# TensorE multiplies of the identity by a table, put ahead of waits outside the four layers' attention

**Profiler page.** How to read it: one execution, slowest core, us unless ns; L and a number is a source line. 1 busy time by engine, 2 the same in 40 slices (tenths; PEclk the granted TensorE clock), 3 DMA queues, 4 the chain that set the end, 5 groups by cost and what they waited for, 6 DMA issues and landing times. The chain is left out here.

```text
span 4514.8 us, 70500 instructions
## 1 busy us (share of the span) xinstructions
PE 4015.5 (89%) x23856; PEld 2483.2 (55%) x23856; DVE 2675.4 (59%) x7163; ACT 1998.7 (44%) x5804; POOL 860.4 (19%) x972
## 2 busy tenths in 40 slices
PE   6887799999999988889968877999999999888898
PEld 4644445655555555555646444565555555555555
DVE  3677566666666644654346775666666666456543
ACT  1732435555445434663227214454554444346632
POOL 2145221122221200000021452211122212000000
PEclk7999999999999998999969999999999999999999
DMA  2000000000000010010010000000000000100000
GB/s 68 24 16 1 16 7 16 22 16 22 16 22 1 25 54 19 7 57 8 1 57 5 16 1 16 7 16 22 16 22 16 22 2 24 54 20 34 30 8 10
DMA packets 15847, 91.84 MB, mean 20 GB/s; under 512 B 2176, under 2 KB 8064, under 8 KB 12032
## 3 DMA queue, kind: packets, MB, share of 16 engines
q1 hardware_dynamic: 15488, 87.27, 5.3%
HBM read 86.22 MB, written 1.05 MB: 19 GB/s over the span
## 5 line engine op out<-in xcount | busy, mean ns | idle before, releaser
L559 PE MATMUL ps_O<-wide,V 128*64 128x256 f32 (+4 forms) x5152 | 596.5, 394 | 1.9 <-ACT wide L583 1.8
L628 ACT ACTIVATE EX<-NB,neg 128x154 f32<-128x154 f32 (+3 forms) x640 | 350.2, 551 | 399.4 <-DVE neg L653 399.2
L601 POOL COPY RX<-recips 128x256 f32<-128x256 f32 (+2 forms) x356 | 156.8, 440 | 1822.9 <-DVE recips L668 1757.2
L679 DVE TENSOR_TENSOR QT<-ps_O,RS 128x512 f32<-128x512 f32 x212 | 146.6, 692 | 444.3 <-PE ps_O L559 444.3
L510 PE MATMUL ps_S<-KT,QT 64*128 64x154 f32 (+7 forms) x1936 | 368.0, 463 | 31.8 <-issue 21.5
L583 ACT ACTIVATE wide<-ps_P 128x512 f32<-128x512 f32 (+2 forms) x648 | 367.6, 569 | 60.9 <-PE ps_P L541 60.8
L394 POOL TENSOR_TENSOR small<-small 128x4 f32<-128x4 f32 x112 | 113.5, 1013 | 1467.8 <-DVE small L379 955.1
L541 PE MATMUL ps_P<-consts,EX 128*128 128x128 f32 (+1 forms) x2148 | 317.3, 281 | 80.0 <-ACT wide L583 41.5
L559 PEld LDWEIGHTS ps_O<-wide,V 128*64 128x64 f32 (+4 forms) x5152 | 266.9, 127 | 194.5 <-issue 110.7
L510 PE MATMUL ps_OUT<-KT,QT 64*128 64x154 f32 (+5 forms) x968 | 336.0, 441 | 0.4 <-ACT EX L628 0.4
L585 DVE COPY wide<-ps_P 128x512 f32<-128x512 f32 (+4 forms) x404 | 259.3, 643 | 117.9 <-PE ps_P L541 117.5
(11 more groups left out here) (345 smaller groups left out, 8154.1 us busy)
## 6 DMA issues: line engine op xcount, KB each, us to landing
weights<-in_w_dram SPq DMA_DIRECT2D x10, 1664.0 KB, 6.8
weights<-in_w_dram SPq DMA_DIRECT2D x2, 6148.0 KB, 17.5
weights<-in_w5next_dram SPq DMA_DIRECT2D x6, 1664.0 KB, 6.8
weights<-in_w_dram SPq DMA_DIRECT2D x2, 4200.0 KB, 13.0
weights<-in_reltab_dram SPq DMA_DIRECT2D x2, 4096.0 KB, 12.3
weights<-in_w_dram SPq DMA_DIRECT2D x8, 640.0 KB, 3.9
weights<-in_w_dram SPq DMA_DIRECT2D x5, 832.0 KB, 4.4
weights<-in_w_dram SPq DMA_DIRECT2D x2, 2050.0 KB, 8.0
```

The source lines that it names most:

```text
L559: ins = pe.matmul(O1[self.slot * j:self.slot * (j + 1), q0 * P:(q0 + self.nq) * P], self.value(c * self.hpc + j, kc), self.probs(rd, j)[:, ...
L601: pool.tensor_copy(RX[:, q0 * P:(q0 + self.nq) * P].rearrange("p (n s) -> p n s", s=self.slot), of.unsqueeze(2).broadcast_to([P, self.nq * ...
L628: ins = act.activation(ex[:, a * N:(a + 1) * N], src, ACT.Exp, bias=neg[:, at:at + 1], scale=-1.0 if self.added else 1.0, accum_out=sums[: ...
L679: dve.tensor_tensor(self.out_chunk(c), O1[:, :], RS[:, c % 2, :], ALU.mult).then_inc(r.av_sb, 1)
```

**Timings so far.**

| | us |
|---|---|
| median of 3 runs | 4514.73 |
| profiled execution, its time | 4516.42 |
| its span | 4514.8 |
| PE busy | 4015.5 (89%) |
| DVE busy | 2675.4 (59%) |
| ACT busy | 1998.7 (44%) |
| POOL busy | 860.4 (19%) |
| mean granted TensorE clock | 0.955 of full speed |

**Task.**

```python
x = _layernorm(x + _L0_attn_ref(x, ...))           # linear attention, elu+1 features, and an MLP
x = _layernorm(x + _L0_xattn_ref(x, ctx_1024, ctx_1024, ...))
x = _layernorm(x + _L0_ffn_ref(x, ...))            # attention with 5 experts in its projections
x = _layernorm(x + _L1_attn_ref(x, ...))           # state-space scan
x = _layernorm(x + _L1_xattn_ref(x, ctx_1024, mask_BxS_bf1, ...))  # four layers: self, cross, MLP
x = _layernorm(x + _L1_ffn_ref(x, ...))            # 4 experts
x = _layernorm(x + _L2_attn_ref(x, ...))
x = _layernorm(x + _L2_xattn_ref(x, ctx_1024, ctx_1024, ...))      # sigmoid attention
x = _layernorm(x + _L2_ffn_ref(x, ...))            # 8 experts by LoRA
x = _layernorm(x + _L3_attn_ref(x, ...))           # causal, relative bias
x = _layernorm(x + _L3_xattn_ref(x, ctx_1024, ctx_1024, mask_BxS2_if1, ...))
x = _layernorm(x + _L3_ffn_ref(x, ...))            # 8 gated experts
```

**Change tried.** A helper `idle` issues n matmuls of the identity by the 512 columns of the cosine table into a given bank, with no semaphore of its own. Calls to it are placed in `Load` and in nine of the steps, mostly just ahead of a wait. What these matmuls write is overwritten by the next product that starts in the bank.

```diff
--- before.py
+++ after.py
@@ -365,6 +365,11 @@
                     eng.scalar_tensor_tensor(dst, src, args[0], args[1], ALU.mult, ALU.mult).then_inc(done, 1)
                 elif kind == "row":
                     eng.tensor_tensor(dst, src, args[0], args[1]).then_inc(done, 1)
+
+        def idle(pe, bank, n=1):
+
+            for _ in range(n):
+                pe.matmul(bank[:, :], ident, K("cos"), start=True, stop=True)
 
         st, mv, ve = small[:, 0:24], small[:, 24:32], small[:, 32:36]
 
@@ -858,6 +863,7 @@
                 pass
 
             def pe(self, pe):
+                idle(pe, S[0], 9)
                 self.nxt.pe_head(pe)
 
             def act(self, act):
@@ -948,6 +954,9 @@
                         t = c - 4
                         ins = pe.matmul(RING[c % 4][:, :], self.kT[:, t * P:(t + 1) * P], w("proj"), start=True, stop=True)
                     ins.then_inc(r.hid, 1)
+                for n in range(4, 8):
+                    pe.wait_ge(r.ready, n)
+                    idle(pe, S[0])
                 pe.wait_ge(r.ready, 8)
                 pe.wait_ge(r.ones, 1)
                 for c in range(4):
@@ -956,12 +965,14 @@
                                         self.vv[:, t, 4 * c:4 * c + 4, :], start=(t == 0), stop=(t == NT - 1))
                 ins.then_inc(r.part, 1)
                 self.nxt.pe_head(pe)
+                idle(pe, S[0])
                 pe.wait_ge(r.part_used, 1)
                 for t in range(NT):
                     for c in range(4):
                         ins = pe.matmul(S[t % 2][:, (t // 2) * 144 + c * 36:(t // 2) * 144 + (c + 1) * 36],
                                         self.qf[:, c, t * P:(t + 1) * P], self.kvb[:, c, :, :], start=True, stop=True)
                 ins.then_inc(r.av, 1)
+                idle(pe, PP[0], 2)
                 for t in range(NT):
                     pe.wait_ge(r.normed, t + 1)
                     ins = pe.transpose(TB[:, t * P:(t + 1) * P], L.XN[:, t, :], ident)
@@ -1045,6 +1056,7 @@
                 self.weights(pe)
                 pe.wait_ge(self.r.xT, 1)
                 mlp_pe(pe, self.r, self.w, self.L.XT, self.prev.took)
+                idle(pe, S[0], 2)
                 self.nxt.pe_head(pe)
 
             def act(self, act):
@@ -1235,6 +1247,8 @@
                     t = g // 3
                     ws = self.wsrc[g % 3].rearrange("p (h e d) -> p h e d", h=self.H, e=E)
                     for e in range(E):
+                        if n == 4:
+                            idle(pe, TB, 3)
                         if n >= 4:
                             pe.wait_ge(r.part_used, n - 3)
                         pe.matmul(HOLD[n % 4][:, :], L.XT[:, t * P:(t + 1) * P], ws[:, :, e, :],
@@ -1242,6 +1256,7 @@
                         n += 1
                         if e == 2 and g >= 2 and (g - 2) % 3 < 2:
                             self.turn(pe, g - 2)
+                idle(pe, TB)
                 self.turn(pe, G - 2)
                 self.nxt.pe_head(pe)
                 pe.wait_ge(r.attnT_sb, 2 * NT)
@@ -1249,6 +1264,9 @@
                 self.att.pe(pe, r, [(r.ready, G)], lambda i: self.turn_back(pe, i), valued=[(self.nxt.r.xT, 1)])
                 self.turn_back(pe, self.att.steps)
                 turned = [S, PP]
+                for n in range(NT + 1, 2 * NT + 1):
+                    pe.wait_ge(r.normed, n)
+                    idle(pe, S[1])
                 for t in range(NT):
                     if t < 2:
                         pe.wait_ge(r.normed, 2 * NT + t + 1)
@@ -1410,6 +1428,7 @@
                 self.weights(pe)
                 pe.wait_ge(r.xT, 1)
                 pe_table(pe, r, self.tab)
+                idle(pe, ps["O0"])
                 pe.wait_ge(r.evac_act, 1)
                 pe.wait_ge(r.evac_dve, 1)
                 for m in range(2):
@@ -1417,10 +1436,12 @@
                         ins = pe.matmul(S[m][0:16, :], w("ab")[:, 32 * c + 16 * m:32 * c + 16 * m + 16],
                                         QT[:, c, :], start=(c == 0), stop=(c == 1))
                 ins.then_inc(r.hid, 1)
+                idle(pe, ps["O0"], 2)
                 pe.wait_ge(r.hid_dve, 1)
                 for c in range(2):
                     ins = pe.matmul(PP[c][:, :], w("c")[0:16, c * P:(c + 1) * P], self.states, start=True, stop=True)
                 ins.then_inc(r.part, 1)
+                idle(pe, ps["O0"])
                 pe.wait_ge(r.part_used, 2)
                 self.prev.took(pe)
                 for t in range(NT):
@@ -1638,6 +1659,7 @@
             def pe(self, pe):
                 r, w, L, E = self.r, self.w, self.L, self.E
                 self.weights(pe)
+                idle(pe, RING[2])
                 pe.wait_ge(r.xT, 1)
                 self.prev.took(pe)
                 for t in range(NT):
@@ -1650,6 +1672,8 @@
                         for c in range(4):
                             for m in range(2 if self.swiglu else 1):
                                 src = w("w3") if m else w("w1")
+                                if self.swiglu and n == 12:
+                                    idle(pe, S[1], 3)
                                 if n >= 4:
                                     pe.wait_ge(r.part_used, n - 3)
                                 pe.matmul(RING[n % 4][:, :], src[:, e * 512 + c * P:e * 512 + (c + 1) * P],
@@ -1962,6 +1990,7 @@
                 ins.then_inc(r.part, 1)
                 for c in range(4):
                     pe.matmul(RING[c][:, :], w("wi")[:, c * P:(c + 1) * P], L.XT[:, :], start=True, stop=False)
+                idle(pe, S[1], 2)
                 for s in range(2):
                     pe.wait_ge(r.part_used, s + 1)
                     for t in range(NT):
```

**Predicted.** The prediction took PE, busy for 89% of the span, to bound the kernel. A clock gain of 140 x 0.6 = 84 us, less 15 us sticking out of waits, gave 69 us and 4447 us, between 4400 and 4500.

**After the run.** Faster: a run takes 1.7% less time than it did.

The kernel with the change takes 4441.16 us (4438.06 to 4443.45, 4 runs) against 4514.63 us (4511.12 to 4522.51, 4 runs) before: a ratio of 0.9834 with a 95% interval of 0.9817 to 0.9851, or 73 us less.

A forecast was written before the change was run, and what follows sets the result against it.

The forecast's parts named there:

- PE bounds the kernel: Whole kernel: PE is busy for 89% of the span and bounds it.
- the clock falls behind its gaps: After stretches with no matmul, the clock is 0.50 while PE is busy again for 4.88 of 5 us.
- 60% of some 370 us of low clock would go: Steps touched: three quarters, 280 us, is PE work setting the end; halving gives 140 us, of which 60% is 84.
- L0Linear would give 36 us: L0Linear: products of 7.04 and 6.88 us take half; about 9 us for each of four lane passes, 36 us.
- what sticks out of the waits costs 15 us: Added matmuls longer than their waits, mostly single ones ahead of short waits, cost 15 us.
- the nine matmuls at the load nothing: Input load of each pair: nine added matmuls sit in a wait as long as they are.
- most of the added matmuls cost little because they sit in waits as long as they are: All touched steps: 150 added matmuls, 134 us of PE work, mostly in waits that are as long.
- The other way out that the prediction named: Added matmuls: clock not held, 1.7 us each, 224 us against about 150 us of waits, about 4580 us; slower: 0.07.

**Why the prediction was right, and where a term was off.**

The main cause of the 73 us is the clock: time at 1.2 GHz fell from 406 to 160 us, by 246 us. With the added matmuls cut to 4 columns, in the same places, the low-clock time was 425 us and the kernel took 4516.7 us, the time of before; so neither the instruction nor its place wins anything without the array work.

That PE bounds the kernel, and that the clock falls behind its gaps: right, but gaps are not the only place. In the first pair, PE waited in L0Linear 5.89 us for GpSimd, and the 32 records behind ran at 1.2 GHz in 7.04 us; with the gap filled they take 3.76 us. The Trainium skill, "TensorE: Matmul & The Clock Gate", section "HAM oscillation — how this bites in real kernels", describes this: groups of matmuls with waits between them, where the array falls back to 1.2 GHz in the wait and each next group starts there. The traces agree in both directions, 7.04 us behind the open gap and 3.76 us behind the filled one. They also show a drop that no gap explains: in L0Linear's second lane of the kernel after, with the gap filled, PE was busy without a break from 78.01 us, almost all of it on products of 36 columns, and the clock was 0.50 from 82 to 84 us (PE busy 2.00 of 2.00 us).

That 60% of some 370 us of low clock would go, with three quarters of it PE work on the path that is then halved, for 84 us: close. 246 us went. The gain before costs can be estimated: 78 us of span and the 10 us that PE came late to the two loads are 88 us, or 0.36 us for each us of low clock removed, where the forecast had 0.375. Costs at other places would add to it. The 370 us were a little high: 21 us of them lay in L3Attention and L3Cross, where the change adds nothing.

That L0Linear would give 36 us, 9 us in each lane pass: over-sized, and by the second lanes. From the first transposes of x to the first products of L0Mlp its four passes took 162 us before and 131.5 us after, 31 us less. The first lanes gave 9.8 and 9.3 us, with the warm start after the load in it, the second lanes 6.1 and 5.6 us. In the second lanes the clock fell again while PE was busy: four transposes kept their 1.09 us, where the first lane's took 0.64 us. The last two added matmuls held PE for 3.40 us (88.09 to 91.49 us), against 1.80 us in the first lane (54.65 to 56.45 us).

That what sticks out of the waits costs 15 us, mostly at single matmuls ahead of short waits, and the nine matmuls at the load nothing: this account was wrong, and that the sum still came out close is partly luck. PE cannot start on the nine until 17.28 us; they take 11.0 us, the inputs are there at 24.17 us, and PE reaches them at 28.12 us, 3.95 us late, and 6.07 us late in the second pair. That is 10 us. With the nine taken out the kernel took 4437.12 us, a ratio to the kernel before of 0.9832 against 0.9834 with them, no difference that the runs can tell. Most of the 10 us comes back by a warm start: without the nine, L0Linear had 17 us more of low clock and took some 7.5 us longer. Two matmuls at the end of L0Mlp's first lane stand ahead of no wait and cost 1.7 us in each pair. What the others cost was not measured.

That most of the added matmuls cost little because they sit in waits as long as they are: right. With only L0Linear's 28 kept, the kernel took 4493.14 and 4489.86 us in two rounds of runs, 19 and 21 us less than before, and the steps behind L0Mlp kept their times to within 4 us: the effect is local. With the same 28 moved behind their waits it took 4516.71 us, so it is the use of the waiting time, and not the added work as such, that makes the difference of 27 us.

The other way out that the prediction named, that the filling doesn't hold the clock, would have cost 1.7 us for each matmul. (By its own terms, 224 less 150 us, its time is about 4590 us and not 4580.) It did not occur as a whole, but in places. 160 us at 1.2 GHz are left, some 40 of them inside the four layers, and with 256 columns in each added matmul instead of 512 the low-clock time was 350 us and the time 4487.59 us: half the filling gave a third of the gain. An example of what is left, by the windows view of the kernel after, is the start of L0Cross's attention:

```profile
120.00:125.00 5.00, 1.86 (x6) 1.18 (x6) 4.39 (x16) 1.52 (x9) 1.09 (x1) 0.74 0.01 2
125.00:130.00 5.00, 5.00 (x26) 4.07 (x25) 1.41 (x5) 3.79 (x18) 0.40 (x1) 0.50 0.00 0
```

PE has 1.86 us of work in five here, the change puts nothing into this gap, and the clock is 0.50 in the next five.

**What to carry to other kernels.**

Where TensorE bounds a kernel and waits in gaps, read the granted clock beside the busy share: the stretch behind a gap can run at half speed while it counts as busy. The time at the low clock, 2 x (1 - mean clock) x span, was 406 us here. At most half of such time is to be had, as the same work at twice the clock takes half as long (7.04 against 3.76 us in L0Linear); this kernel lost 246 us of it and became 73 us faster. Wide matmuls that wait for no other engine, into a bank that is free, bought this for little where they stood ahead of a wait and were no longer than it; behind the wait they cost about what they won. Check each place by its own wait in the trace, as those without one cost their full 0.86 us each. Then look at the clock of the kernel after: in L0Linear's second lane it fell with the gap filled.

**What the runs showed of the hardware.**

- In L0Linear of the kernel before, PE was busy for 4.88 of 5 us with products of 36 columns and the granted clock stayed at 0.50 for all of them; with matmuls of 4 columns added in front it was the same (5.00 of 5 us, 0.50). With four matmuls of 512 columns at the same place, behind the gap, the clock was 1.00 when they were done. With the gap filled, the same 36-column products ran at 1.00 from the first to the last in the first lane of each pair. In the second lane the clock fell while PE was at them without a break, in both pairs (0.50 from 82 to 84 us in the first). The Trainium skill, "TensorE: Matmul & The Clock Gate", section "Part 1: The HAM clock gate", says that throttled is the default state and that activity releases it. The run with the four wide matmuls behind the gap agrees, at 6.37 us for them; I had expected them to stay at 1.7 us each and the products behind them slow as well. If activity is taken to be busy time, the traces do not agree: with the 36-column products PE was busy for 5.00 of 5 us and the clock stayed at 0.50.
- A float32 matmul of 128 x 128 by 512 columns takes 0.86 us at 2.4 GHz (from the start of two at the end of L0Mlp to the next product, 1.72 us) and 1.7 us at 1.2 GHz (the same for two behind the waits, from 59.74 to 63.18 us, 3.44 us). One of 4 columns still took 0.39 us at the high and 0.59 us at the low level.
